# Few-key output products of two heads issued together also for heads 25 to 31 of a decoder layer kernel

### What is the reference?

```python
def _L0_xattn_ref(hidden_states, key_value_states, attention_mask, position_bias, ln_weight, w_q, w_k, w_v, w_out):
    x = _rmsnorm(hidden_states, ln_weight)
    h_q = (x @ w_q.T).reshape(b, lq, H, DH)
    h_k = (key_value_states @ w_k.T).reshape(b, lk, H, DH)
    h_v = (key_value_states @ w_v.T).reshape(b, lk, H, DH)
    score = jnp.einsum('bqhd,bkhd->bhqk', h_q, h_k)
    score = score + position_bias[None]
    m = attention_mask[:, None]
    score = jnp.where(m, score, -jnp.inf)
    score = jax.nn.softmax(score, axis=-1)
    score = jnp.where(m, score, 0.0)
    attn = jnp.einsum('bhqk,bkhd->bqhd', score, h_v).reshape(b, lq, H * DH)
    out = attn @ w_out.T
    return hidden_states + out
```

### What does the change do?

The rule that says which heads go in pairs becomes a function, `paired`, and its upper range begins at head 25 rather than at head 32. Before, heads 0 to 6 and 32 to 38 were those; now 0 to 6 and 25 to 38. `turned_in` gives, for n = 24 to 35:

| n | 24 | 25 | 26 | 27 | 28 | 29 | 30 | 31 | 32 | 33 | 34 | 35 |
|---|---|---|---|---|---|---|---|---|---|---|---|---|
| before | 24 | 25 | 26 | 27 | 28 | 29 | 30 | 31 | - | 32 | 33, 34 | - |
| after | 24 | - | 25, 26 | - | - | 27, 28 | 29, 30 | - | - | 31, 32 | 33, 34 | - |

The transposes of step n are issued in cycle n+1, the output products in cycle n+2. The waits that count on `turned_in` (`turn_of`, `next_turn`) follow.

```diff
+def paired(head):
+    return 0 <= head < LEAD_K or 2 * BLOCK - LEAD_K - 1 < head < 2 * BLOCK + LEAD_K
+
+
 def turned_in(n):
-    if n >= 0 and n % (2 * BLOCK) >= LEAD_K:
+    if n >= 0 and not paired(n):
         return (n,)
     if n % GH == 2:
         return (n - 1, n)
     if n % GH == 1:
-        return (n - 1,) if n % (2 * BLOCK) == 1 else (n - 2, n - 1)
+        return tuple(head for head in (n - 2, n - 1) if paired(head))
     return ()
```

### What did one profiled run look like?

The page is one execution under the profiler, slowest core; times in us unless marked ns, Lnnn a source line. Parts: engine busy times, 40 slices in busy tenths (PEclk is TensorE's granted clock), DMA queues, the critical chain, the costliest instruction groups (busy, mean ns, idle before and its releaser), DMA issues.

```text
span 727.4 us, 12319 instructions
## 1 busy us (share of the span) xinstructions
PE 704.4 (97%) x4074; PEld 553.0 (76%) x4074; DVE 523.2 (72%) x850; ACT 408.2 (56%) x748; POOL 95.3 (13%) x88
## 2 busy tenths in 40 slices
PE   8999999999999899999999999999999999999993
PEld 6788887888889888777667778877766548888882
DVE  6656779668736677666987777676699978677766
ACT  6343233332346667666776776756677774454542
POOL 2000000038000910000000000000004002303704
PEclk9999999999999999999999999999999999999998
DMA  8456652255464766467898776657798624434541
GB/s 286 170 189 242 205 175 86 89 201 174 145 216 146 235 218 219 170 220 244 284 333 296 250 244 216 225 180 236 233 307 300 202 91 142 159 130 131 167 165 60
DMA packets 70680, 145.09 MB, mean 199 GB/s; under 512 B 7920, under 2 KB 8192, under 8 KB 69984
## 3 DMA queue, kind: packets, MB, share of 16 engines
q1 hardware_dynamic: 69200, 137.26, 56.7%
q0 software_dynamic: 1200, 6.70, 2.5%
q10 hardware_dynamic: 224, 0.39, 0.2%
HBM read 142.23 MB, written 2.10 MB: 198 GB/s over the span
## 4 chain that ended last, share of the span: by engine, by line
PE 84%; DVE 6%; DMA 3%; issue 2%; ACT 2%; POOL 1%; SPq 1%; ACTq 0%; DVEq 0%; POOLq 0%
PE bank L585 35%; PE acc L585 15%; PE acc L897 9%; PE bank L797 8%; PE bank L877 8%; PE bank L762 7%; DMA a_raw<-a 2%; PE bank L775 1%; PE bank L828 1%; DMA b_raw<-b 1%; PE bank L619 1%; DVE a_lo L1382 1%; DVE score L1644 1%; DVE b_lo L1382 1%; ACT a_hi L1090 1%
## 5 line engine op out<-in xcount | busy, mean ns | idle before, releaser
L1382 DVE TENSOR_TENSOR a_lo<-a_raw,a_hi 128x1024 fp32r<-128x1024 f32 (+3 forms) x47 | 57.8, 1231 | 79.2 <-ACT a_hi L1090 68.4
L585 PE MATMUL bank<-feat_hi,a_hi 128*128 128x512 f32 x260 | 101.9, 392 | 1.4 <-DVE a_lo L1382 1.4
L585 PE MATMUL bank<-feat_lo,a_hi 128*128 128x512 f32 x260 | 101.2, 389 | 0.0
L585 PE MATMUL acc<-b_hi,tile_hi 128*128 128x512 f32 x224 | 87.4, 390 | 0.8 <-DVE tile_lo L1382 0.8
L585 PE MATMUL acc<-b_hi,tile_lo 128*128 128x512 f32 x224 | 87.2, 389 | 0.0
L897 PE MATMUL acc<-u_sb,prob_t 32*128 32x512 f32 x512 | 71.5, 634 | 0.9 <-ACT u_sb L1281 0.9
L1107 ACT ACTIVATE tile_hi<-pair 128x512 fp32r<-128x512 f32 x53 | 33.3, 628 | 66.3 <-DVE pair L1444 36.3
L797 PEld LDWEIGHTS bank<-t_ring,xn 128*128 128x128 f32 x512 | 62.1, 192 | 8.5 <-issue 7.2
L585 PE MATMUL bank<-feat_hi,a_lo 128*128 128x512 f32 x172 | 67.0, 389 | 0.0
L1250 ACT ACTIVATE t_ring<-bank 128x512 f32<-128x512 f32 x64 | 38.2, 597 | 50.9 <-PE bank L762 50.4
L485 POOL TENSOR_SCALAR scale<-moments 128x4 f32<-128x4 f32 (+1 forms) x9 | 2.6, 285 | 479.9 <-DVEq L1505 479.6
(11 more groups left out here) (161 smaller groups left out, 1652.7 us busy)
## 6 DMA issues: line engine op xcount, KB each, us to landing
wq<-wqn SPq DMA_DIRECT2D x64, 256.0 KB, 3.0
wqi<-ax SPq DMA_DIRECT2D x64, 256.0 KB, 3.4
wv<-wvh SPq DMA_DIRECT2D x64, 256.0 KB, 3.7
wo<-bx SPq DMA_DIRECT2D x64, 256.0 KB, 4.2
a_raw<-w SPq DMA_DIRECT2D x22, 512.0 KB, 3.9
wk<-ax SPq DMA_DIRECT2D x43, 256.0 KB, 3.9
a_raw<-a SPq DMA_DIRECT2D x21, 512.0 KB, 5.1
b_raw<-b SPq DMA_DIRECT2D x34, 256.0 KB, 2.6
```

The source lines that it names most:

```text
L585: mm = pe.matmul(out_ap, w, x, start=start and k == 0, stop=stop and k == len(products) - 1, skip_group_check=True)
L1382: return dve.tensor_tensor(out_ap, whole, high, ALU.subtract)
```

### How fast was the old version?

| | |
|---|---|
| time, median of 3 (lowest to highest) | 729.01 us (728.27 to 730.88) |
| the profiled execution: its time, its span | 729.15 us, 727.4 us |
| TensorE busy | 704.4 us, 97% of the span |
| VectorE busy | 523.2 us, 72% |
| ScalarE busy | 408.2 us, 56% |
| TensorE share of the chain that ended last | 84% |
| output products, L897 | 512 records, 71.5 us busy |
| stretch 395 to 436 us: TensorE, VectorE, ScalarE busy | 41.00, 29.83, 29.79 us |
| granted TensorE clock in that stretch | 1.00 of full speed (2.4 GHz) |

### What happened to the run time?

The edit hardly moved the run time (+0.20%).

The changed kernel took 730.82 us, median of 20 runs (730.13 to 732.33); the kernel before took 729.2 us beside it (20 runs, 728.16 to 730.88). The ratio is 1.0020, with a 95% interval of 1.0014 to 1.0026: slower by 1.5 us (1.0 to 1.9); the two medians alone differ by 1.6 us.

The account below looks back on a forecast made before the run. TensorE was taken as the bound, busy for all 41.00 us from 395 to 436 us. Gains of -1.5 us, waits of +2.4 and about 0.1 us for the split took 729.0 to 730.0 us, range 728.2 to 731.8 us.

Parts of the forecast that it names:

- four pairs save 0.84 us: Heads 25 to 32 on TensorE: four pairs at 1.93 us replace eight single issues at 1.07 us, saving 0.8 us.
- A wait in three reading cycles and none in cycle 33: Cycles 27, 29, 30: `outer` waits 0.75 to 0.85 us each for ScalarE's keys copy, 2.3 to 2.5 us; cycle 33 none.
- The hand-over from ScalarE back to TensorE: Cycle labelled 28: keys' copies end at 411.59 us, `outer` can start only near 411.65 us.
- `outer` cheaper by 0.2 us where no products stand before it: Cycles 27, 29, 30: `outer` takes 0.86 us behind other matmuls, not 1.06 behind products; another 0.6 us saved.
- a loss of up to 0.1 us each for the restart: TensorE restarting after a wait should lose the short form of `outer`, up to 0.1 us each.
- Transposes were counted as nothing: Cycles around the new pairs: the forecast's sum has no term for transposes.
- The next keys' split late by 0.1 us: Split of the next keys, ready only half a microsecond early before: costs about 0.1 us.
- The rival: Reading cycles: early copies or two heads' transposes keep waits below 0.3 us each; 728.3 us; no separate chance given.

### Why was the prediction right, though one term had the wrong sign?

The main cause: in cycles 27, 29 and 30 of the loop, which make keys and read kept values (reading cycles), the output products had stood between the keys and `outer` (values times output weights). Keys and `outer` share PSUM bank 1, and the products hid ScalarE's copy of the keys. Without them `outer` waits three times, 2.98 us of chain in all (four transposes run inside, so TensorE stands still for 2.5 us), which is more than the 0.84 us that pairing saves. The number that shows it: moving the products behind `outer` in the kernel before, without any pairs, made seven such waits and cost 7.1 us (736.62 against 729.53 us); and the changed kernel with `outer` put behind the group's scores in two of the three cycles took 729.50 us, as much as the kernel before.

Point by point, for the stretch that the change touches (from the keys of cycle 25 to the queries of cycle 36), forecast at +1.0 us and measured at +1.78 us (the whole kernel: +1.5 us, 1.0 to 1.9):

- Two heads together add 1.93 us, two alone 2 x 1.07 = 2.14 us; four pairs save 0.84 us. Right: every pair in the chain after has 1.93 us.
- A wait in three reading cycles and none in cycle 33, where the values stand between keys and `outer`. Right in place and number. In size it was put at 2.3 to 2.5 us, behind the transposes. Measured from the end of the keys it is 1.00, 0.99 and 0.99 us; less the 0.36 us of transposes that ran there before, it is 2.6 us, 0.2 us more than the forecast counted. The hand-over from ScalarE back to TensorE takes 0.20 us, where 0.06 was assumed.
- `outer` cheaper by 0.2 us where no products stand before it, together 0.6 us. This step failed. The 0.86 us form was read where `outer` follows other matmuls without a gap. Behind a wait it takes 1.10 us, more than the 1.06 us behind products: +0.12 us in place of -0.6. The prediction named a loss of up to 0.1 us each for the restart, but its sum left it out. These 0.7 us are nearly the whole distance from +1.0 to +1.8 us. Where the wait was covered, in the run with `outer` behind the scores, it did take 0.86 us.
- Transposes were counted as nothing. Fewer are visible on the chain after: 0.12 us less in each of cycles 26 to 30 and 32, 0.12 more in 31 and 34, together -0.48 us. No transpose is gone: these 0.48 us are the four that run inside the waits of cycles 27 and 30.
- The next keys' split late by 0.1 us. Not seen as such: in cycle 28 the keys took 1.60 us on the chain, 1.55 before.

The terms as measured close: -0.84 + 0.12 + 2.98 - 0.48 = +1.78 us. Some luck is in the distance: beside the failed term, the waits came out 0.2 us dearer, the transposes 0.1 us cheaper (the 0.48 us less the 0.36 us counted with the waits) and the split 0.1 us cheaper, and these three cancel. And the range of 728.2 to 731.8 us was so wide that no change at all would have lain in it too; what bears out the mechanism is the three waits in the trace, not the time.

The rival, that transposes or an early copy fill the gap so that the kernel ends at 728.3 us, fell by the trace: ScalarE began its copies 0.02 to 0.04 us after the keys' end in both kernels, and two transposes cover 0.24 of 1.00 us in cycles 27 and 30, none in cycle 29.

What stays open: whether all of the pairs' gain could be had. With the wait of cycle 27 also covered, by keys ahead of queries, the kernel took 729.23 us, and another wait of 0.7 us, for the copy of `outer` out of the same bank, stood in its place. No run removed both. Nor did a run give `outer` a bank of its own: that the shared bank makes `outer` wait is read from the kernel's code and from the trace, which names the copy of the keys as what `outer` waited for.

### What carries over to other kernels?

Before work is moved out of a slot of a saturated engine, ask what that slot was hiding: here 1.07 us of products hid 1.0 us of copying out of a shared bank, though the wait list of before had no entry for it. Look for two users of one buffer on either side of the slot, take the copy's duration from the other engine's timeline, add the hand-over both ways, and add the restart of the waiting engine. Where the grouping is wanted all the same, put other ready work into the slot, and check the next user of that buffer too.

### What did the runs show of the hardware?

- Where matmuls over 32 rows and over 128 rows follow each other, TensorE took about 0.2 us more on the chain, each way. One head's products add 1.07 us, a second directly behind it 0.86 (1.93 - 1.07). Behind products `outer` adds 1.06, not 0.86; queries 1.09, not 0.89; a group's scores 1.98, not 1.78; the bias matmuls 0.66, not 0.46. Keys show less of it: 3.06 us behind products, 3.00 behind queries, 2.87 behind transposes. The cost didn't go away when, in the kernel before, the products were put behind `outer`: it moved to what came next, and the stretch grew by 1.3 us more than expected. That the change of rows is the cause isn't shown by a run that varies it alone. The Trainium skill, "TensorEngine Tiling (Array Packing)", section "Key Properties", says that changing the tiling mode drains TensorE; these rows fit that, with about 0.2 us as its price here.
- A matmul group that starts behind a wait of about a microsecond loses 0.24 us against one in an unbroken stream (`outer` 1.10 against 0.86 us), at a granted clock of 1.00, full speed, in this stretch. The Trainium skill, "TensorE: Matmul & The Clock Gate", section "Single matmul latency", gives a single bf16 matmul a fixed part of 166 ns at full clock, beside the time of its columns; for this fp32 matmul of two records the rows show somewhat more, 0.24 us.
- The copy's end on ScalarE to TensorE's next matmul took 0.20 us in all three waits of the changed kernel (403.13 to 403.33 us), and 0.14 to 0.22 us from the copy of `outer` to the keys where those waited for it; the keys' end to the copy's start 0.02 to 0.04 us.
